# Causal attention over 2048 keys on four heads at a time, with a separate column sum that GpSimd adds up in part

### What is the reference?

```python
def _L0_attn_b_ref(x, Wq, Wk, Wv, Wo):        # x: 2 x 2048 x 512, 16 heads of 32
    q = (x @ Wq).reshape(B, T, H, Dh)
    k = (x @ Wk).reshape(B, T, H, Dh)
    v = (x @ Wv).reshape(B, T, H, Dh)
    scores = jnp.einsum('bthd,bshd->bhts', q, k)
    mask = jnp.tril(jnp.ones((T, T), dtype=scores.dtype))
    scores = scores * mask
    attn = jax.nn.softmax(scores / T ** 0.5, axis=-1)
    out = jnp.einsum('bhts,bshd->bthd', attn, v).reshape(B, T, H * Dh)
    return out @ Wo
```

### Which lines change?

The attention now takes four heads (a quad) at a time, 8 quads of 40 units. The pieces for the peaks become groups: four matmuls on 32 rows each, of the high parts alone, into four banks, and VectorE takes the maximum of all four banks with one instruction; one group at a time holds the four banks, and the turns of the peaks and of the results take their place between groups. The scores keep their 97 rows and use two banks in turn. The products with the values go to four strips of 32 rows of one bank, without the column of ones. The sums of the exponentials come from a further set of four matmuls with a stationary block of ones, into another bank. In the later three chunks of queries, GpSimd adds up the exponentials of 3, 5 and 7 of the full units into one tile, and one set of four matmuls sums that tile in place of one set for each of those units. The weight of later keys is worked out chunk by chunk. Values, sums of later values and context are kept in DRAM by token in place of by pair. The experts' weights are loaded and split again for e2, where before they stayed in SBUF.

```diff
--- before.py
+++ after.py
...
+        groups = [(i, k) for i in range(TQ) for k in range(i // TT + 1)]
+        GROUPS = len(groups)
+        last_group = [groups.index((TT * c + TT - 1, c)) for c in range(QC)]
+        LAG = 2
         KEPT = 5
-        RING = 3
-        DIAGONALS = TQ
...
+        SHARED = {0: (), 1: (0, 1, 3), 2: (0, 1, 3, 5, 7), 3: (0, 1, 3, 5, 7, 9, 11)}
+        SHARED_UNITS = [units.index((c, j)) for c in range(QC) for j in SHARED[c]]
...
-        exps = [sbuf(f"exps{n}", [P, 2, CHUNK]) for n in range(KEPT)]
+        exps = [sbuf(f"exps{n}", [P, QUAD, CHUNK]) for n in range(KEPT)]
+        shared = sbuf("shared", [P, QUAD, CHUNK])
+        ones = sbuf("ones", [P, B_DIM])
...
-        PIECE_BANKS, SCORE_BANKS, PRODUCTS = (0, 1, 2), (3, 4, 5), 6
...
+        SCORE_BANKS, OUT_BANK, SUM_BANK = (4, 5), 6, 7
+        TURNED_PEAKS, TURNED_OUT, TURNED_SUMS = 0, 0, 1
...
+            def mask_diagonal(g, u):
+
+                pool.wait_ge(exp_done, QUAD * (UNITS * g + u + 1))
+                corner = exps[u % KEPT][:, :, 0:P]
+                pool.tensor_tensor(
+                    corner, corner, since[:].rearrange("p (a q) -> p a q", a=1).broadcast_to([P, QUAD, P]), ALU.mult
+                ).then_inc(diagonal_masked, 1)
+
+            def add_share(g, u):
+                c, j = units[u]
+                mine = SHARED[c]
+                n = mine.index(j)
+                if n == 0:
+                    return
+                pool.wait_ge(exp_done, QUAD * (UNITS * g + u + 1))
+                if n == 1:
+
+                    wait_for(pool, sums_done, column_sums(UNITS - 1) * g + column_sums(first_unit[c] - 1))
+                    other = exps[(first_unit[c] + mine[0]) % KEPT]
+                else:
+                    pool.wait_ge(share_added, shares(UNITS - 1) * g + shares(u) - 1)
+                    other = shared
+                pool.tensor_tensor(shared[:], other[:], exps[u % KEPT][:], ALU.add).then_inc(share_added, 1)
...
+            def group(e, g, ahead, n):
+
+                i, k = groups[n]
+                eq, q = (1 - e, g + 1) if ahead else (e, g)
+                if i % TT == 0 and k == 0:
+                    pe.wait_ge(queries_high_loaded[i // TT], 16 * (q + 1))
+                    pe.wait_ge(keys_high_loaded[i // TT], 16 * (q + 1))
+                take_ring(g, "group", -ahead, n)
                 width = min(CHUNK, P * (i + 1) - CHUNK * k)
-                pe.matmul(
-                    banks[:, piece_bank(n), 0:width], queries[e][0:ROWS, h, tile(i)],
-                    keys[e][0:ROWS, h, CHUNK * k : CHUNK * k + width], start=True, stop=True,
-                ).then_inc(piece_filled, 1)
-
-            def turn_peaks(g):
...
+                for h in heads:
+
+                    wait_for(pe, exp_done, QUAD * (UNITS * g + u) + h - 1)
                     pe.matmul(
-                        banks[:, score_bank(u, h), 0:width], keys[e][0 : ROWS + 1, h, tile(j)],
-                        queries[e][0 : ROWS + 1, h, q0 : q0 + width], start=True, stop=True,
+                        banks[:, SCORE_BANKS[h % 2], 0 : CHUNK - q0],
+                        keys[0 : ROWS + 1, j // TT, h, tile(j % TT)], queries[0 : ROWS + 1, c, h, q0:],
...
+                for h in range(QUAD):
+                    rows = slice(B_DIM * h, B_DIM * (h + 1))
                     last = pe.matmul(
-                        banks[64 * h : 64 * h + WITH_SUM, PRODUCTS + c % 2, CHUNK - width :], values[e][:, j, h, :],
-                        exps[u % KEPT][:, h, 0:width], start=j == 0, stop=j == TT * c + TT - 1,
+                        banks[rows, OUT_BANK, CHUNK - width :], values[e][:, j, rows], exps[u % KEPT][:, h, 0:width],
+                        start=j == 0, stop=j == TT * c + TT - 1,
                     )
                 last.then_inc(products_done, 1)
 
...
+            def add_columns(g, c, what, width, first, last):
+
+                if first:
+                    wait_for(pe, copied, 2 * (QC * g + c))
+                for h in range(QUAD):
+                    done = pe.matmul(
+                        banks[B_DIM * h : B_DIM * (h + 1), SUM_BANK, CHUNK - width :], ones[:], what[:, h, 0:width],
+                        start=first, stop=last,
+                    )
+                done.then_inc(sums_done, 1)
+
+            def sums(g, u):
+                c, j = units[u]
+                if u not in SHARED_UNITS:
+                    first = next(n for n in range(TT * c + 1) if n not in SHARED[c])
+                    add_columns(g, c, exps[u % KEPT], width_of(u), j == first, j == TT * c + TT - 1)
+                if flushes(u):
+                    pe.wait_ge(share_added, shares(UNITS - 1) * g + shares(u))
+                    add_columns(g, c, shared, CHUNK, False, False)
+
+            def at(e, g, u, phase):
+                if u == 0 and held[0] is not None:
+                    kind, back, which = held[0]
+                    held[0] = (kind, back + 1, which)
+                of = quads_of(e, g, phase)
+                due = [(ahead, n) for ahead, n in groups_at(u) if ahead in of] if u < UNITS else []
+                if scored(phase):
+                    scores(g, u, (0, 1))
+                for ahead, n in due[:1]:
+                    group(e, g, ahead, n)
+                ep, gp, up = lagged(e, g, u, phase, LAG)
+                if up is not None:
+                    products(ep, gp, up)
+                if scored(phase):
+                    scores(g, u, (2, 3))
+                if up is not None:
+                    sums(gp, up)
+                for c in range(QC):
+                    ahead, turned_at = TURN_AT[c]
+                    if u == turned_at and ahead in of:
+                        turn_peaks(g, ahead, c)
+                for ahead, n in due[1:]:
+                    group(e, g, ahead, n)
+                _, _, up = lagged(e, g, u, phase, LAG + 1)
+                if up in end_unit:
+                    turn_sums(g, int(u < LAG + 1), end_unit.index(up))
+
...
+            def take_group(g, n):
+                i, k = groups[n]
                 before = min(CHUNK, P * i - CHUNK * k)
-                dve.wait_ge(piece_filled, PIECES * g + n + 1)
+                diagonal = k == i // TT
+                dve.wait_ge(group_filled, GROUPS * g + n + 1)
+                if diagonal:
+                    dve.tensor_tensor(
+                        scratch[i % 2][:], banks[:, 0:QUAD, before : before + P],
+                        upto[:].rearrange("p (a s) -> p a s", a=1).broadcast_to([P, QUAD, P]), ALU.mult,
+                    ).then_inc(group_masked, 1)
                 if before:
-                    last = dve.tensor_reduce(piece_peaks[:, h, i, k : k + 1], banks[:, piece_bank(n), 0:before], AX.X, ALU.max)
-                if k == i // TT and before:
-                    last = dve.tensor_tensor_reduce(
-                        scratch[n % (RING + 1)][:], banks[:, piece_bank(n), before : before + P], upto[:], 1.0, -BIG, ALU.mult, ALU.max,
-                        piece_peaks[:, h, i, 4:5],
+                    dve.tensor_reduce(
+                        piece_peaks[:, :, i, 2 if diagonal else 3 + k], banks[:, 0:QUAD, 0:before], AX.X, ALU.max
+                    ).then_inc(group_taken, 1)
+                if diagonal:
+                    dve.wait_ge(group_masked, TQ * g + i + 1)
+                    dve.tensor_reduce(piece_peaks[:, :, i, 1], scratch[i % 2][:], AX.X, ALU.max).then_inc(
+                        candidates_ready if before else group_taken, 1
                     )
...
             def load_context(i):
-                b, c = divmod(i, T // CHUNK)
-                for t in range(TT):
-                    sp.dma_start(
-                        mixed[i % 2][:, t, :].rearrange("p (g c) -> p g c", c=PAIR_DIM),
-                        context[
-                            b * HEAD_PAIRS : (b + 1) * HEAD_PAIRS, c * CHUNK + t * P : c * CHUNK + (t + 1) * P, :
-                        ].rearrange("g p c -> p g c"),
-                    ).then_inc(context_loaded[i % 2], 16)
+                sp.dma_start(
+                    mixed[i % 2][:], context[i * CHUNK : (i + 1) * CHUNK, :].rearrange("(t p) d -> p t d", p=P)
...
+    v, later, context = (scratch(n, [TOKENS, D]) for n in ("v", "later", "context"))
     conv_attention(nc, x, x1, w)
-    with ExitStack() as ctx:
-        experts = Experts(nc, ctx, w)
-        routed_experts(nc, x1, x2, experts, "e1", load_experts=True)
+    with ExitStack() as sems:
+        experts = routed_experts(nc, sems, x1, x2, "e1", w)
         project_qkv(nc, x2, qT, kT, v, later, w)
         causal_product_attention(nc, qT, kT, v, later, context, w)
         project_context(nc, context, x2, x3, w)
-        routed_experts(nc, x3, out, experts, "e2", load_experts=False)
+        routed_experts(nc, sems, x3, out, "e2", w, experts)
 
 
```

(123 more changed lines are left out.)

585 lines of the change are left out of this document (307 added, 278 removed).

### What does the profiler show before the change?

The page is one execution under the profiler, slowest core; times in us unless marked ns, Lnnn a source line. Parts: engine busy times, 40 slices in busy tenths (PEclk is TensorE's granted clock), DMA queues, the critical chain, the costliest instruction groups (busy, mean ns, idle before and its releaser), DMA issues. The chain is left out here.

```text
span 2936.6 us, 41015 instructions
## 1 busy us (share of the span) xinstructions
PE 2678.4 (91%) x12304; PEld 1655.1 (56%) x12304; DVE 1614.7 (55%) x3751; ACT 1092.6 (37%) x2488; POOL 625.3 (21%) x537
## 2 busy tenths in 40 slices
PE   6999997699879998799999999999999999696988
PEld 5777776476657776344444444444444443574766
DVE  4555554566343322766766676766667662234664
ACT  3444544111022121055555455555455556211110
POOL 1333332222033331111111111111111111002220
PEclk9999998899989999599999999999999999897999
DMA  3111200322255555712333333333123320662222
GB/s 113 44 43 53 75 29 29 136 95 86 72 178 169 180 163 154 124 39 55 65 60 60 60 59 65 65 60 64 44 50 65 56 42 8 172 180 100 100 86 72
DMA packets 374714, 247.46 MB, mean 84 GB/s; under 512 B 276017, under 2 KB 282801, under 8 KB 374577
## 3 DMA queue, kind: packets, MB, share of 16 engines
q1 hardware_dynamic: 372400, 237.66, 30.8%
q0 software_dynamic: 2176, 8.39, 0.8%
HBM read 153.47 MB, written 92.27 MB: 84 GB/s over the span
## 5 line engine op out<-in xcount | busy, mean ns | idle before, releaser
L1758 ACT ACTIVATE exps_b<-banks_b 128x512 f32<-128x512 f32 (+3 forms) x1280 | 611.9, 531 | 586.1 <-PE banks_b L1676 546.1
L1776 DVE TENSOR_REDUCE piece_peaks_b<-banks_b 128x1 f32<-128x512 f32 (+3 forms) x1152 | 660.2, 598 | 306.6 <-PE banks_b L1642 300.1
L1694 PE MATMUL banks_b<-exps_b,values_b 128*33 128x512 f32 (+3 forms) x2560 | 598.6, 549 | 0.0
L1642 PE MATMUL banks_b<-keys_b,queries_b 96*128 96x512 f32 (+3 forms) x1280 | 523.6, 436 | 19.8 <-DMA keys_b<-kT 17.9
L1642 PEld LDWEIGHTS banks_b<-keys_b,queries_b 96*128 96x128 f32 x1280 | 241.7, 197 | 425.2 <-DVE piece_peaks_b L1776 223.2
L1676 PE MATMUL banks_b<-queries_b,keys_b 97*128 97x512 f32 (+3 forms) x1280 | 386.4, 382 | 27.1 <-ACT exps_b L1758 18.9
L1610 POOL TENSOR_TENSOR exps_b<-exps_b,since_b 128x256 f32<-128x256 f32 x256 | 186.6, 729 | 1052.8 <-ACT exps_b L1758 1052.5
L1676 PEld LDWEIGHTS banks_b<-queries_b,keys_b 97*128 97x128 f32 x1280 | 237.1, 195 | 95.7 <-ACT exps_b L1758 42.7
L1694 PEld LDWEIGHTS banks_b<-exps_b,values_b 128*33 128x33 f32 x2560 | 95.9, 110 | 189.3 <-issue 166.4
L989 ACT ACTIVATE xT_high_e<-banks_e 128x512 fp32r<-128x512 f32 x64 | 34.3, 601 | 341.0 <-PE banks_e L197 341.0
L57 PE MATMUL banks_e<-up_high_e,hiddenT_high_e 128*128 128x512 f32 x256 | 109.3, 427 | 43.3 <-DVE result_e L1097 35.0
(11 more groups left out here) (251 smaller groups left out, 4329.6 us busy)
## 6 DMA issues: line engine op xcount, KB each, us to landing
queries_b<-qT SPq DMA_DIRECT2D x192, 128.0 KB, 3.0
keys_b<-kT SPq DMA_DIRECT2D x192, 128.0 KB, 3.0
x_e<-x SPq DMA_DIRECT2D x16, 1024.0 KB, 5.6
result_e<-x SPq DMA_DIRECT2D x16, 1024.0 KB, 5.6
x_a<-x SPq DMA_DIRECT2D x8, 1024.0 KB, 7.5
result_a<-x SPq DMA_DIRECT2D x8, 1024.0 KB, 5.5
x<-result_a SPq DMA_DIRECT2D x8, 1024.0 KB, 4.3
x<-result_e SPq DMA_DIRECT2D x8, 1024.0 KB, 4.3
```

What stands on the lines that cost most here:

```text
L1642: pe.matmul(banks[:, piece_bank(n), 0:width], queries[e][0:ROWS, h, tile(i)], keys[e][0:ROWS, h, CHUNK * k : CHUNK * k + width], start=Tru ...
L1694: last = pe.matmul(banks[64 * h : 64 * h + WITH_SUM, PRODUCTS + c % 2, CHUNK - width :], values[e][:, j, h, :], exps[u % KEPT][:, h, 0:wid ...
L1758: act.activation(exps[u % KEPT][:, h, 0:width], banks[:, score_bank(u, h), 0:width], ACT.Exp, scale=B_SCALE).then_inc(exp_done[h], 1)
L1776: last = dve.tensor_reduce(piece_peaks[:, h, i, k : k + 1], banks[:, piece_bank(n), 0:before], AX.X, ALU.max)
```

### What were the times without the change?

| | |
|---|---|
| time, median of 3 runs | 2933.3 us (2928.52 to 2935.84) |
| span of the profiled execution | 2936.6 us |
| TensorE matmul busy | 2678.4 us, 91% |
| VectorE busy | 1614.7 us, 55% |
| ScalarE busy | 1092.6 us, 37% |
| GpSimd busy | 625.3 us, 21% |
| HBM traffic | 247.46 MB, mean 84 GB/s |
| packets under 512 bytes | 276017 of 374714 |

### What happened to the run time?

The kernel now needs 5.9% more time.

The changed kernel takes 3101.14 us (median of 4 runs, 3091.9 to 3123.32) against 2930.91 us (4 runs). The ratio is 1.0593, 95% interval 1.0553 to 1.0633: slower by 6%, where 2712 us had been forecast.

A forecast was written before the change was run, and what follows sets the result against it. TensorE was taken to bound the attention, busy for 154.79 of 160 us. Quads of 135 us for two pairs of 164 take off 8 x 29 = 232 us, e2 gives about 10 back: 2712 us, range 2610 to 2830.

The forecast's parts named there:

- TensorE needs 113 us for a quad: Attention: scores 1.3 us a full unit, groups, products and column sums 2.8 us; some 113 us a quad against 164.
- waiting adds 22 us: Attention: TensorE waits in order for VectorE (about 121 us a quad) and ScalarE, so 135 us a quad was taken.
- 8 quads of 135 us replace 8 times two pairs of 164 us: Attention: each quad saves 29 us against two pairs, 8 x 29 = 232 us less in all.
- loading weights again for e2 costs 10 us: In e2 the first product, 21 us after the load begins before the change, waits longer for weights: about 10 us back.
- GpSimd's additions fit beside this: Attention: GpSimd's additions of exponentials fit beside the other engines' work in a quad of 135 us; no cost given.
- The named way to a slower kernel: Attention: sets of four don't overlap, groups 1.8 us, products 1.1, sums 0.7; ends near 3080 us; slower given 0.06.

### Why was the prediction wrong?

It forecast 2712 us by a sum of four steps: TensorE needs 113 us for a quad, waiting adds 22 us, so that 8 quads of 135 us replace 8 times two pairs of 164 us, and loading weights again for e2 costs 10 us. The kernel took 3101 us, 6% longer than the one before, and a quad 176.9 us. The step that failed is the 113 us for TensorE's work: the work was sized too small, and that it could run at the lower clock had no term. Of the 42 us by which a quad was missed, by an estimate from the rows below, about 24 are the work, about 16 the same work at the lower clock and 2 the waiting.

**The main cause.** In the changed kernel one group of four matmuls holds four banks of PSUM until VectorE has read all 2048 columns, 2.29 us, and the turns of peaks and results need the same banks. TensorE works in a fixed order, so it stops at each handover: for 110.7 us in a stretch of 1100 us. After its stops the granted clock falls to the lower of its two levels (1.2 and 2.4 GHz), for about 10 us behind one stop of 2.71 us; in 1300 to 2400 us it was 0.82, where it had been 0.98, with 40 stays at the lower level, each right behind a stop, and 399 us in all. With VectorE reading the first 128 columns of each group alone (the peaks are then not those of the whole row), those stops fell to 32.0 us, the clock rose to 0.95 and the time fell from 3101.1 to 2856.6 us, below the 2932 us of the kernel before. Of these 244.5 us up to 55.0 belong to a VectorE instruction held up by GpSimd, told below, which that run also avoids. Between two kernels without any additions on GpSimd, the shorter reading alone took the time from 3013.5 to 2868.2 us, 145.3 less. So the slowdown is mainly the handover of the banks with what it does to the clock, and not the amount of TensorE's work. VectorE's amount of work is not it either: before, it was busy for 742.91 of 1100 us, after for 617.48, while TensorE's idle time rose from 32 to 151 us. That one holder of all four banks turns this into stops is argued from this; no run gave the groups a second set of banks.

The stops and the clock don't move in step. Three kernels with nearly the same stops before the four banks and nearly the same number of stays at the lower level stayed there for different times, the longer the less TensorE had to do: 201 us without GpSimd's additions, 328 us with them and the negation on ScalarE, 516 us without them and with most column sums left out. No run changed the clock alone, so how the loss divides between stops and clock is known only by the estimate above.

**TensorE's need for a quad, 113 us, was too small.** The products were sized by an instruction count taken for a count of heads: a product of one head is two instructions. By the rows of the kernel before a full unit cost 4 x 0.442 + 4 x 0.323 + 8 x 0.267 = 5.2 us and not 4.1; that 40 x 4.1 us came to the 164 us of two pairs was luck, as 16 of the 40 units are diagonal and most of these narrower. At the higher clock a set of four products of 512 columns took 1.06 us and not 0.6, a set of column sums 1.06 us as well, and the four scores 2 x 0.73 us and not 1.3. With the maxima taken over 128 columns TensorE was busy for 92% of 148.4 us, some 137 us a quad at a clock of 0.95; in the changed kernel it was busy for 949.05 of 1100 us, 152.6 us a quad, at 0.82. The 137 us are still less than the 158 us that two pairs took before, so this error made the forecast gain too large, but didn't make the kernel slower. And as two pairs took 158.1 us and not 164, 8 x 5.9 = 47 us of the forecast gain weren't there to be had.

**The allowance for waiting, 22 us a quad, was nearly right for the stops and left out the clock.** The forecast saw that filling and reading the four banks alternate and that TensorE waits in order. TensorE stood idle for 150.6 us in 1100, which is 24 us of a quad of 177 us. That the same work then also runs slower had no term in the sum. It assumed throughout that an instruction costs what its row showed at a clock near 1.

**"GpSimd's additions fit beside this" was wrong.** An addition takes 4.56 us. About one of the four negations of peaks in a quad (9 of 32) fell into one, lasted some 3.9 to 4.5 us in place of 0.17, and ended with it. Moving the negation to ScalarE alone took 55.0 us off (3046.1 us). Leaving all additions out took 87.6 us off (3013.5 us), though TensorE then has 12 sets of column sums more for a quad; the 32.6 us beyond the negation came as the time at the lower clock fell from 328 to 201 us. The Trainium skill, "SBUF — State Buffer", section "Who interferes with whom", says that VectorE in a 2-port mode, which `tensor_scalar` can enter, shares a port pair with GpSimd, and "Whoever issues first gets the shared pair for the whole instruction"; the trace agrees, with 2065.23 us for the end of the negation and 2065.19 for that of the addition. The same section of the Trainium skill holds that `tensor_reduce` never contends on this chip; the trace agrees, with 0.25 us, as everywhere, for the reduction to `peaks_b` that ran inside the same addition.

**The named way to a slower kernel wasn't the one.** It gave 3080 us if the sets of four didn't overlap. They do: 0.58 us for a group whose matmuls last 566 ns each, in place of 1.8, and 1.06 us for the products of four heads where two heads took 1.07 before. The lengths that it named for products, 1.1 us, and for sums, 0.7 us a unit, did come true (1.06 us, and 1.06 in some two thirds of the units), but because each product and each sum is two instructions. That the time came out near 3080 us is luck. Nor is it that the column sum, a 33rd column before, now costs its own matmuls: with most of the sums left out, and no additions on GpSimd, the kernel took 3065.6 us and not less than the 3013.5 us with all of them, at a clock of 0.77 against 0.91.

**e2 cost nothing.** The forecast took 10 us for weights loaded again; the first product came 20.8 us after the load, as before (20.9).

### What carries over to other kernels?

Before making operations wider, look at what a wider tile holds: a set of four that fills four banks leaves a ring of one, and the writer then waits for the whole read at each handover. Count a stop of TensorE twice, for its own length and for the stretch at the lower clock behind it (10.0 us in the mean here); taking work off a TensorE that stops anyway can make the kernel slower, as it did here by 52.1 us. Work moved to GpSimd is not free because GpSimd is idle: look which VectorE instruction can fall into one of its long ones, and what waits for that.

### What was not expected of the hardware?

- Less work made the kernel slower by 52.1 us (3065.6 against 3013.5 us) as the mean granted clock fell from 0.91 to 0.77. The stops before the four banks stayed as they were (90.3 and 90.2 us of 1100), and the clock fell about as often; it stayed low for 516 us in place of 201. The Trainium skill, "TensorE: Matmul & The Clock Gate", section "Part 1: The HAM clock gate", says that "the default state is throttled, and activity releases the throttle"; these two runs agree, and so does the stop of 2.71 us at 2064 us in the changed kernel (1.00 ahead of it, 0.50 behind).
- The same set of eight instructions for four products took 1.06 us at the higher clock (2061.24 us) and 1.94 us at the lower (2068.24 us). Two scores of 512 columns took 0.73 us there and 1.22 us at the lower clock (2001.72 us).
- A GpSimd addition of 128 x 2048 took 4.56 us, longer in all than TensorE's four sums of a unit (1.06 us) that it replaces.
